# First attention: query roots as a power on GpSimd, keys scaled head by head, angles and sine placed later, one wait narrowed

**Profile.** How to read it: one execution, slowest core, us unless ns; L and a number is a source line. 1 busy time by engine, 2 the same in 40 slices (tenths; PEclk the granted TensorE clock), 3 DMA queues, 4 the chain that set the end, 5 groups by cost and what they waited for, 6 DMA issues and landing times. The chain is left out here.

```text
span 1215.5 us, 18230 instructions
## 1 busy us (share of the span) xinstructions
PE 1056.1 (87%) x5996; PEld 797.1 (66%) x5996; DVE 791.5 (65%) x2103; ACT 599.4 (49%) x1982; POOL 345.4 (28%) x385
## 2 busy tenths in 40 slices
PE   6679996899999999758787899997878889799998
PEld 2457763678878888535466897896554555567775
DVE  5789926887246666746885742744766677776645
ACT  6466633477122211356764642641336889564442
POOL 0311103112042000265541311224016777661000
PEclk9899998999999999888898999999887999899999
DMA  8011100010000000400004000002000000000000
GB/s 300 28 44 44 53 1 1 18 28 1 20 25 1 1 1 1 173 1 1 2 16 198 1 1 1 1 1 101 1 1 1 2 2 2 1 1 1 11 7 18
DMA packets 14012, 33.75 MB, mean 28 GB/s; under 512 B 4064, under 2 KB 7776, under 8 KB 12896
## 3 DMA queue, kind: packets, MB, share of 16 engines
q1 hardware_dynamic: 13920, 32.59, 7.7%
HBM read 31.53 MB, written 1.05 MB: 27 GB/s over the span
## 5 line engine op out<-in xcount | busy, mean ns | idle before, releaser
L1330 POOL TENSOR_TENSOR S<-S,row_sum 128x512 f32<-128x512 f32 x64 | 66.5, 1040 | 299.1 <-DVE row_sum L1700 166.9
L1244 ACT ACTIVATE S<-bank,n_max 128x128 f32<-128x128 f32 (+1 forms) x384 | 134.0, 401 | 28.7 <-DVE n_max L2064 28.6
L1423 POOL TENSOR_TENSOR S<-S,n_sum 128x512 f32<-128x512 f32 (+2 forms) x104 | 103.2, 1011 | 94.6 <-DVE n_sum L2074 94.4
L503 PE MATMUL bank<-A,H 128*128 128x256 f32 x512 | 114.0, 380 | 0.0
L503 PEld LDWEIGHTS bank<-A,H 128*128 128x128 f32 x512 | 96.0, 190 | 14.1 <-issue 1.4
L1070 ACT ACTIVATE S<-bank,neg_max,q_rstd 128x128 f32<-128x128 f32 x128 | 56.9, 454 | 76.9 <-DVE neg_max L1491 76.9
L1244 ACT ACTIVATION_READ_ACCUMULATOR S<-bank,n_max 128x1 f32 x384 | 93.9, 246 | 0.0
L2064 DVE TENSOR_REDUCE n_max<-bank 128x4 f32<-128x512 f32 (+1 forms) x96 | 61.4, 642 | 44.9 <-PE bank L893 44.0
L906 PEld LDWEIGHTS bank<-consts,S 128*128 128x128 f32 (+1 forms) x400 | 46.2, 147 | 62.7 <-POOL S L1423 51.5
L518 PE MATMUL bank<-xT,A 128*128 128x512 f32 x128 | 65.1, 633 | 21.9 <-ACT S L1053 19.9
L906 PE MATMUL bank<-consts,S 128*128 128x128 f32 (+1 forms) x400 | 64.7, 299 | 21.1 <-POOL S L1423 15.5
(11 more groups left out here) (286 smaller groups left out, 2713.1 us busy)
## 6 DMA issues: line engine op xcount, KB each, us to landing
Bw<-in_L_wo SPq DMA_DIRECT2D x2, 2048.0 KB, 12.4
Bw<-in_moe_w SPq DMA_DIRECT2D x1, 3072.0 KB, 13.9
A<-in_moe_w SPq DMA_DIRECT2D x1, 2992.0 KB, 9.9
A<-in_L_wq SPq DMA_DIRECT2D x1, 2048.0 KB, 12.3
Bw<-in_L_wqT SPq DMA_DIRECT2D x1, 2048.0 KB, 7.6
x_sb<-in_x SPq DMA_DIRECT2D x2, 512.0 KB, 9.1
A<-in_L_wk SPq DMA_DIRECT2D x1, 1024.0 KB, 7.8
Bw<-in_L_wvT SPq DMA_DIRECT2D x1, 1024.0 KB, 6.6
```

The costliest lines, as they stand in the source:

```text
L503: mm = nc.tensor.matmul(bank[6 + b // 2][:, (b % 2) * D:(b % 2 + 1) * D], heads[:, h, b * P:(b + 1) * P], out_w[s][:, h, :], start=(h == 0 ...
L1244: e = nc.scalar.activation(np_ring[gi % 6][:, cols], bank[2 + gi % 4][:, cols], ACT.Exp, bias=n_max[:, slot, 4 * j + u:4 * j + u + 1], acc ...
L1330: nc.gpsimd.tensor_tensor(v, v, broadcast(row_sum[:, h, :], [P, CB, P]), ALU.mult)\
L1423: nc.gpsimd.tensor_tensor(p, p, broadcast(total, [P, m, w]), ALU.mult).then_inc(n_pn, 1)
```

**Timings so far.**

| what | value |
|---|---|
| median of 3 runs | 1216.66 us |
| the profiled execution | 1217.25 us, its span 1215.5 us |
| busy share of the span, TensorE, VectorE, ScalarE, GpSimd | 87%, 65%, 49%, 28% |
| first half of the first attention: first query product to last context product | 39.2 to 159.5 us |
| second half, the same | 195.7 to 312.7 us |
| granted TensorE clock, 20 to 40, 40 to 60, 60 to 80 us | 1.00, 0.74, 1.00 |
| granted TensorE clock, 180 to 200, 200 to 220 us | 1.00, 0.74 |
| 120 to 140 us: busy TensorE, VectorE, ScalarE, GpSimd | 19.52, 18.56, 13.94, 4.16 us |

**Task.**

```python
def rmsnorm(x, g, eps=EPS):
    var = jnp.mean(jnp.square(x), axis=-1, keepdims=True)
    return x * jax.lax.rsqrt(var + eps) * g
...
q = rmsnorm(q, gq)
k = rmsnorm(k, gk)
scores = jnp.einsum('bhqd,bkhd->bhqk', q, k) * scale
attn = jax.nn.softmax(scores, axis=-1)
out = jnp.einsum('bhqk,bkhd->bqhd', attn, v)
...
x = x + jnp.tanh(g_xattn[0]) * _L0_xattn_ref(_layernorm(x, axis=-1), ctx_1024, ...)
```

**Patch.** The root of a query becomes one power instruction on GpSimd (`query_root`), and VectorE only forms its argument (`q_var`); the unpacking becomes a function of its own, placed behind the row maximum. VectorE scales the keys of heads 0 and 1 only; GpSimd scales heads 2 and 3 ahead of the loop and one head in each turn of it. The angles move to turn 12 of the first half's loop, tanh and sine to turn 17 of it, the use of the sine to turn 2 of the second half, and the product `gqk` of the two norm weights to a place right behind the key roots. The sum of squares of head 0 in the second half waits for one residual addition in place of two.

```diff
@@ TensorE, wide @@
-                            pe.wait_ge(k_scaled_g if i % 2 else k_scaled_v, 8 * a + i // 2 + 1)
+                            if i < 2:
+                                pe.wait_ge(k_scaled_v, 2 * a + i + 1)
+                            else:
+                                pe.wait_ge(k_scaled_g, (HEADS - 2) * a + i - 1)
...
-                                pe.wait_ge(resid_done, 2 * n)
+                                if n:
+                                    pe.wait_ge(resid_done, 2 * n - 1)
@@ ScalarE, wide @@
                     copy_products(0)
-
-                    act.wait_ge(ld["rows"], 160)
-                    nc.scalar.activation(tg[:, :], gates[:, :], ACT.Tanh).then_inc(tg_ready, 1)
-                    act.wait_ge(trig_arg, 1)
-                    nc.scalar.activation(trig[:, 4:6, :], trig[:, 2:4, :], ACT.Sin).then_inc(trig_sin, 1)
...
                 for i in range(HEADS + 3):
+                    if n == 0 and i == HEADS + 1:
+                        (the same four lines)
@@ GpSimd, wide @@
-                    for h in range(1, HEADS, 2):
-                        (key h times its root)
+                def scale_key(h):
+                    (key h times its root)
...
+                def query_root(h):
+                    pool.wait_ge(ss_read, base + h + 1)
+                    nc.gpsimd.tensor_tensor(q_rstd[:, h, :], q_var[:, h % 2, :], minus_half.broadcast_to([P, CB]), ALU.pow)\
+                        .then_inc(q_root, 1)
+
+                if s == 0:
+                    pool.wait_ge(g_chain, 1)
+                    for h in (2, 3):
+                        scale_key(h)
+                    query_root(0)
                 for h in range(HEADS):
+                    if s == 0 and h + 4 < HEADS:
+                        scale_key(h + 4)
+                    if s == 0 and h + 1 < HEADS:
+                        query_root(h + 1)
                     pool.wait_ge(rs, base + h + 1)
@@ VectorE @@
-            def rsqrt_and_unpack(dst, v, scale, eps, width, ss_index, p, high):
-                (12 Newton instructions of 128x4 between the 4 of the unpacking)
+            def unpack(p, high):
+                (the 4 instructions of the unpacking, each waiting for the one before)
...
                 rsqrt(flat, flat, 1.0 / P, 1e-5, 64).then_inc(k_rstd, 1)
+                if a == 0:
+                    dve.wait_ge(ld["rows"], 160)
+                    ts(gqk[:, 2:3], gqk[:, 0:1], gqk[:, 1:2], float(P) ** -0.5, ALU.mult, ALU.mult).then_inc(gqk_set, 1)
...
-                for h in range(0, HEADS, 2):
+                for h in range(2):
                     (key h times its root)
...
-                    angles()
...
-                            k = HEADS * c + h
-                            if k < 24:
-                                rsqrt_and_unpack(q_rstd[:, h, :], ss, 1.0 / P, 1e-5, CB, base + h + 1, k // 2, k % 2)
-                            else:
-                                link(rsqrt(q_rstd[:, h, :], ss, 1.0 / P, 1e-5, CB, base + h + 1))
+                            ts(q_var[:, h % 2, :], ss, 1.0 / P, 1e-5, ALU.mult, ALU.add).then_inc(ss_read, 1)
...
                         if s == 0:
+                            dve.wait_ge(q_root, base + h + 1)
                             stt(neg_max[:, h, :], neg_max[:, h, :], -1.0, q_rstd[:, h, :], ALU.mult, ALU.mult)\
...
+                    h = i - 1
+                    if s == 0 and 0 <= h < HEADS and HEADS * c + h < 24:
+                        unpack((HEADS * c + h) // 2, h % 2)
...
-                    if n == 0 and i == HEADS:
+                    if n == 0 and i == 12:
+                        angles()
+                    if n == 1 and i == 2:
                         rotations()
```

More of the change, by code:

```diff
@@ L179, in build @@
         q_rstd = sb("q_rstd", [P, HEADS, CB])
+        q_var = sb("q_var", [P, 2, CB])
         neg_max = sb("neg_max", [P, HEADS, CB])
@@ L323, in build @@
         centring, wq_mm, wq_cp = sem("centring"), sem("wq_mm"), sem("wq_cp")
-        mask_set, gqk_set, ss_read = sem("mask_set"), sem("gqk_set"), sem("ss_read")
+        mask_set, gqk_set, ss_read, q_root = sem("mask_set"), sem("gqk_set"), sem("ss_read"), sem("q_root")
         g_mm, u_mm, g_act, h_done, d_mm = sem("g_mm"), sem("u_mm"), sem("g_act"), sem("h_done"), sem("d_mm")
@@ L1044, in wide @@
                 for i in range(HEADS + 3):
+                    if n == 0 and i == HEADS + 1:
+                        act.wait_ge(ld["rows"], 160)
+                        nc.scalar.activation(tg[:, :], gates[:, :], ACT.Tanh).then_inc(tg_ready, 1)
+                        act.wait_ge(trig_arg, 1)
+                        nc.scalar.activation(trig[:, 4:6, :], trig[:, 2:4, :], ACT.Sin).then_inc(trig_sin, 1)
                     if i < HEADS:
@@ L1313, in wide @@
                     pool.wait_ge(k_cp, 16 * a + 16)
-                    for h in range(1, HEADS, 2):
-                        v = heads[:, h, :].rearrange("p (b d) -> p b d", b=CB)
-                        nc.gpsimd.tensor_tensor(v, v, broadcast(k_ss[:, h, :], [P, CB, P]), ALU.mult)\
-                            .then_inc(k_scaled_g, 1)
+                def scale_key(h):
+                    v = heads[:, h, :].rearrange("p (b d) -> p b d", b=CB)
+                    nc.gpsimd.tensor_tensor(v, v, broadcast(k_ss[:, h, :], [P, CB, P]), ALU.mult)\
+                        .then_inc(k_scaled_g, 1)
                 def low_m(h):
@@ L1597, in residual @@
                 dve.wait_ge(y_ready, 2 * n + j + 1)
+                if n == 0:
+                    dve.wait_ge(tg_ready, 1)
                 x = x_sb[:, CB * c + 2 * j:CB * c + 2 * j + 2, :]
@@ L1611, in residual @@
                 i.then_inc(resid_done, 1)
-            def rsqrt_and_unpack(dst, v, scale, eps, width, ss_index, p, high):
-                x, y, t = (newton[:, k, 0:width] for k in range(3))
+            def unpack(p, high):
                 packed, block_scale = fp4_slot[p % 3]
@@ L1623, in rsqrt_and_unpack @@
                     dve.wait_ge(ld[f"fp4_{p % 3}"], 32 * (p // 3 + 1))
[L1624 to L1637, removed]
+                link(ts(bits.bitcast(I32), packed.bitcast(I32), 24 if high else 28, 6,
+                        ALU.logical_shift_left, ALU.arith_shift_right))
+                link(ts(bits.bitcast(U32), bits.bitcast(U32), 0x81C00000, None, ALU.bitwise_and))
+                link(ts(biased, bits, 2.0 ** -120, 2.0 ** 126, ALU.add, ALU.mult))
                 stt(ff0[p // 4][:, high, 512 * (p % 4):512 * (p % 4) + 512], biased, -64.0, block_scale,
                     ALU.add, ALU.mult).then_inc(fp4_done, 1)
[L1640 to L1648, removed]
                 dve.wait_ge(fp4_done, 2 * p + high + 1)
@@ L2138, in angles @@
                 link(ts(qn_col[:, :], qn_col[:, :], NAR[2].scale, None, ALU.mult))
-                ts(gqk[:, 2:3], gqk[:, 0:1], gqk[:, 1:2], float(P) ** -0.5, ALU.mult, ALU.mult).then_inc(gqk_set, 1)
                 ang, turns, args = trig[:, 0, :], trig[:, 1, :], trig[:, 2:4, :]
```

**Estimate beforehand.** TensorE was taken to bound the first attention's head loops, its waits being what can be won: 8.2 + 2.5 + 8.1 + 2.5 + 12 - 2.5 = 31 us, so 1186 us, between 1179 and 1199.

**Effect.** The edit saved 1.4% of the run time.

| | before | after |
|---|---|---|
| median | 1216.94 us (1216.0 to 1218.19, 4 runs) | 1199.17 us (1196.67 to 1203.97, 4 runs) |
| ratio | | 0.9858, 95% interval 0.9826 to 0.989 |
| the profiled execution, its span | 1217.25 us, 1215.5 us | 1198.73 us, 1196.9 us |

The kernel is 17.8 us faster (1.4%), 13 us less than the 31 us forecast, and its median lies just over the upper end of the range. Measured again later, the same two kernels took 1194.87 and 1218.47 us, ratio 0.9814 (0.9796 to 0.9831); what differs between the two times is said with the last experiment.

What follows compares the result with a forecast made beforehand.

Steps and rivals of the forecast that it cites:

- 9.5 us net: Head loops of the first attention: 12 us of TensorE's waits go, less 2.5 us of stall for angles and rotations.
- Start: Start of first attention: keys and angles leave TensorE's path, winning 8.2 us of wait and some 2.5 us of slow clock.
- Passage into the second half: Second half: two keys and the narrower wait free 8.1 us of waiting for the residual addition, plus 2.5 us of clock.
- I expect 12 of these 17.5 us to go: Inside the loops: of TensorE's waits, 11.5 us for ScalarE's squares and 6.0 us for scaled probabilities, 12 us go.
- room for a key, a power and a multiplication: GpSimd in the loops: these three, 1.04 to 1.5 us each, take at most 3.6 us in a turn of 5.5.
- the Newton chain's time: VectorE in the loops: about 3.5 us a head gives way to one power of 1.04 us on GpSimd.
- 2 to 3 us for angles and rotations together: Stall that angles (3.6 us of VectorE) in turn 12 and rotations in turn 2 may cost; 2.5 us in the sum.
- my way to the other side: GpSimd and VectorE slow each other: turns 6.6 us, not 5.5; 32 turns eat the gain, about 1220 us; slower 0.03.

Runs made afterwards that it cites:

- the last experiment: The changed kernel itself, unaltered, measured again beside the kernel before on the same chip: 1194.87 us beside 1218.47 us, ratio 0.9814.

**Why the prediction was right in direction and wrong in size.**

The kernel became 17.8 us faster (ratio 0.9858; 0.9814 when measured again), where I had forecast 31 us. The cause of the gain is the end of two stalls of TensorE, at the start of the first attention and between its halves: by the traces they gave 10.1 and 8.8 us of the 21.0 us that the first attention got shorter. The cause of the miss is that the head loops in between, whose VectorE work the change cuts, gave 3.3 us (2.2 us with the end of the second half) in place of 9.5 us net, because the key scaling given to GpSimd holds VectorE up: with it left out of the loops, their turns took 13.4 us less, about as much as the forecast was off. The turns follow VectorE, and the scaling costs it 0.72 us a turn, as much as it saves by the power.

- **Start: 8.2 us of waiting for the angles and 2.5 us of slow clock were forecast to go, 10.1 us measured.** Right. But of the two moves that I credited together, keys and angles, one would have done. With the angles put back ahead of the loop the start took the same 6.56 us, and with all 16 keys scaled ahead of it the same 6.57 us. Beside the early product of the norm weights, which both of these kernels have and whose own part was not tried, either move alone ends the stall; the change made both, and each had its price later.
- **Passage into the second half: 8.1 us of waiting for the residual addition and 2.5 us of slow clock were forecast to go, 8.8 us measured.** Right for the wait. The clock did not fully recover: between 190 and 200 us it was granted at 0.84 in the mean, at the lower level of 1.2 GHz from 190 to 193 us, after TensorE had been busy 6.50 of the 10 us before. With the angles back the passage ran at 1.00 and was 1.7 us shorter. It was mainly the cut to two keys on VectorE that won this: with all keys ahead the passage took 5.2 us more. The narrowed wait was not tried by itself; in the trace after, the residual addition ends at 190.8 us and TensorE reaches the sums at 192.9 us, so there the wider wait would have held nothing back. With all keys ahead it did count: VectorE's reading came 0.66 us after the start of the residual addition, and 2.96 us after it before the change.
- **"I expect 12 of these 17.5 us to go", of TensorE's waits for the squares and for the scaled probabilities inside the loops, less 2.5 us for the angles and rotations: 3.3 us measured.** This is the step that failed. I asked whether GpSimd had room for a key, a power and a multiplication (3.6 us of a turn), found that it had, and took the Newton chain's time as won for VectorE. The trace shows what I left out: two instructions of VectorE that only work in SBUF stand still in a turn while GpSimd passes over a 128x512 operand. The bias of 128x4 elements takes 0.92 us (0.53 us before) beside the multiplication of the probabilities, and the second unpacking instruction 1.15 us in place of 0.43 us beside the new key scaling. With 0.53 us of waiting for the root, VectorE's turn is 5.61 us, the mean of the 5.46 and 5.76 us that alternated before. With the key scaling in the loop left out the turn was 4.89 us and the first attention 15.1 us shorter; with power instructions of 128x4, just as long, in its place, 4.89 us and 15.1 us shorter, too. That is direct proof of the second hold; of the first, the bias, there is only the trace. And with nothing left out, but the keys scaled ahead of the loop, the same 30 turns took 17.2 us less than before the change (156.2 us against 173.4 us). So moving the root to GpSimd could pay what was forecast for it and more; the key scaling in the loop took it away.
- **The angles' price.** I gave 2 to 3 us for angles and rotations together. Turn 12 alone grew by 2.5 us (8.08 us; 5.61 us with the angles put back), and the turn with the rotations by 1.5 us (6.47 us, against 5.02 us in the first half). Together they are 4 us. I had let part of that vanish in reserves that a VectorE of 5.61 us a turn doesn't have.
- **That GpSimd and VectorE "slow each other down"** was my way to the other side, at 6.6 us a turn, and slower had a chance of 0.03. It was what happened, at a smaller price: it ate the gain of the loops and none of that of the stalls. A mechanism that I could name should have stood in the sum, not only among the chances.

The Trainium skill, page "SBUF — State Buffer", section "SBUF: two separate sides", calls the pair of ports that GpSimd shares with some instructions of VectorE (those in a 2-port mode or with two SBUF inputs) an "exclusive lock, not a bandwidth split", held for the whole instruction. The trace agrees for 128x512 operands: VectorE's instruction ends 0.28 us after the key scaling, with no partial slowing. It doesn't agree for a power of 128x4 elements: while one ran for 1.36 us, the second and third unpacking instruction, on 128x512, kept 0.43 us each.

Which part of the change did what, by undoing one at a time (first attention, 273.5 us with all): the power on GpSimd, together with the unpacking's place behind the row maximum, won 8.5 us; the keys' place lost 8.7 us; the angles' place lost 4.2 us, 1.7 us of it by the clock. The kernel with the keys scaled ahead of the loop and all else as changed was 1186.9 us, ratio 0.9726. Keys ahead and angles back together were not tried.

**What to carry to other kernels.**

When work moves from VectorE to GpSimd, write down for each instruction of GpSimd which instruction of VectorE it will meet: beside a copy out of PSUM a key scaling cost at most 0.25 us of a turn, beside an unpacking in SBUF it cost 0.72 us. A busy engine in the profile isn't always a working one; compare the mean of a shape with that of the same shape elsewhere. And when a stall has two causes in a row, see whether one move ends it before paying for both.

**What the runs showed of the hardware.**

A power on GpSimd takes 1.01 us for 128x4 elements, almost as long as its multiplication of 128x512 (1.04 us), but it leaves VectorE free: two instructions on 128x512 beside it kept their 0.43 us. The holding goes both ways: beside a shift of VectorE on 128x512 the key scaling took 1.30 us in place of 1.04 us, and the small power 1.36 us in place of 1.01 us.

TensorE at its own pace of 5.27 us isn't the floor of each single turn of another engine: after a long turn VectorE followed at 4.89 us for as long as TensorE was ahead.
